# Adaptive layer norm block: the FFN sum of the last half batch split between GpSimd, TensorE and VectorE

**Trace summary.** One profiled execution on the slowest core, in us unless ns is written; L12 is line 12 of the kernel. 1 busy time (PEld: TensorE's weight loads), 2 busy tenths in 40 slices (PEclk: granted clock), 3 DMA queues, 4 the chain that ended last, 5 costly groups with the idle time before them and its releaser, 6 DMA issues. The chain is left out here.

```text
span 184.6 us, 4052 instructions
## 1 busy us (share of the span) xinstructions
PE 174.5 (95%) x1244; PEld 149.2 (81%) x1244; DVE 160.5 (87%) x452; ACT 140.9 (76%) x310; POOL 125.7 (68%) x159
## 2 busy tenths in 40 slices
PE   7999999799999999999999999999999999995982
PEld 7998997798699778986898689877987798863861
DVE  1538567996999999999999999999999989989993
ACT  2093494148999999989998999899989997738940
POOL 4445524829895979996999699969998467445000
PEclk9999999999999999999999999999999999999999
DMA  5971149255530000150011001100110030001016
GB/s 186 340 249 18 18 138 336 106 193 178 147 117 0 5 0 0 57 174 2 2 60 57 0 0 60 59 0 5 57 57 0 4 115 2 0 0 57 4 58 228
DMA packets 13161, 14.25 MB, mean 77 GB/s; under 512 B 2594, under 2 KB 12234, under 8 KB 13012
## 3 DMA queue, kind: packets, MB, share of 16 engines
q1 hardware_dynamic: 11876, 12.68, 21.1%
q10 hardware_dynamic: 1264, 1.32, 2.1%
HBM read 9.76 MB, written 4.24 MB: 76 GB/s over the span
## 5 line engine op out<-in xcount | busy, mean ns | idle before, releaser
L551 ACT ACTIVATE relu<-D,relu_bias_h,w1h 128x256 f32<-128x256 f32 x96 | 48.6, 591 | 1.6 <-PE D L834 1.6
L1085 DVE SCALAR_TENSOR_TENSOR D<-relu,w2h,D 128x256 f32<-128x256 f32 x84 | 40.2, 478 | 0.9
L355 POOL TENSOR_SCALAR xn<-xs,negmean,rstd 128x256 f32<-128x256 f32 x58 | 32.2, 572 | 1.7 <-issue 1.4
L384 POOL TENSOR_TENSOR h_lo<-h_full,h_hi 128x512 fp32r<-128x512 f32 x16 | 20.6, 1288 | 11.4 <-ACT h_hi L501 11.3
L394 POOL TENSOR_TENSOR xs<-xs,y 128x512 f32<-128x512 f32 x15 | 19.3, 1289 | 11.8 <-DVE y L1070 11.8
L1007 DVE BATCH_NORM_STATS2 stat<-xs 128x6 f32<-128x256 f32 x60 | 21.6, 411 | 2.7 <-DMA xs<-L_attn_x 2.7
L347 POOL TENSOR_TENSOR rstd<-veps,minus_half 128x4 f32<-128x4 f32 x15 | 15.4, 1024 | 10.7 <-DVE veps L1019 9.6
L1044 DVE TENSOR_REDUCE negmax<-B 128x1 f32<-128x128 f32 (+3 forms) x31 | 15.0, 483 | 4.3 <-PE B L790 4.0
L508 ACT ACTIVATE probs<-B,negmax 128x128 f32<-128x128 f32 (+3 forms) x31 | 16.7, 537 | 2.2 <-DVE negmax L1044 2.0
L679 PE MATMUL C<-v_hi,pt_hi 128*128 128x256 f32 x80 | 16.0, 298 | 1.9 <-DVE pt_lo L1050 1.8
L1070 DVE SCALAR_TENSOR_TENSOR y<-C,rden,gates 128x256 f32<-128x256 f32 x32 | 13.9, 475 | 2.3 <-DMA gates<-gate_scratch 1.3
(11 more groups left out here) (177 smaller groups left out, 487.4 us busy)
## 6 DMA issues: line engine op xcount, KB each, us to landing
xs<-L_attn_x SPq DMA_DIRECT2D x7, 512.0 KB, 4.0
out<-xs SPq DMA_DIRECT2D x14, 256.0 KB, 2.2
gates<-gate_scratch SPq DMA_DIRECT2D x1, 1792.0 KB, 9.7
bias_all<-bout_scratch SPq DMA_DIRECT2D x1, 768.0 KB, 4.2
wmod_sb<-L_wmod SPq DMA_DIRECT2D x2, 256.0 KB, 3.5
wmod_sb<-L_wmod ACTq DMA_DIRECT2D x2, 256.0 KB, 4.2
wmod_sb<-L_wmod SPq DMA_DIRECT2D x1, 512.0 KB, 6.8
xs<-L_attn_x SPq DMA_DIRECT2D x1, 256.0 KB, 2.9
```

What stands on the lines that cost most here:

```text
L355: pool.tensor_scalar(xn[n][:, i, :], xs[:, b, i, :], negmean[n][:, i:i + 1], rstd[n][:, i:i + 1], ALU.add, ALU.mult).then_inc(xn_p[n], 1)
L384: pool.tensor_tensor(h_lo[:, k, :], h_full[0][:, k, :], f(h_hi[:, k, :]), ALU.subtract).then_inc(h_lo_made, 1)
L551: act.activation(half_unit(u), expand_bank(b, 0)[:, 0:HS], ACT.Relu, bias=relu_bias_h[:, u:u + 1], scale=w1h[:, u:u + 1]).then_inc(relu_a, 1)
L1085: dve.scalar_tensor_tensor(acc[b % 2][:, 0:HS] if u == INNER - 1 else running, half_unit(u), w2h[:, u:u + 1], running, ALU.mult, ALU.add). ...
```

**Old kernel.**

- time, median of 3 runs: 188.18 us (186.31 to 188.57)
- profiled execution: 186.4 us, span 184.6 us
- TensorE products: 174.5 us busy, 95%
- VectorE: 160.5 us, 87%
- ScalarE: 140.9 us, 76%
- GpSimd: 125.7 us, 68%
- granted TensorE clock: 1.0 of full speed

**Task.**

```python
mod = (_silu(c) @ wmod).reshape(B, 6, 1, -1)          # B = 8, D = 256
sa, ca, ga, sb, cb, gb = (mod[:, n] for n in range(6)) # |ga|, |gb| at least 0.25
h = layernorm(x) * (1 + ca) + sa                       # x: 8 x 512 x 256, float32
x = x + ga * causal_attention(h, WQ, WK, WV)           # one head of width 256
h = layernorm(x) * (1 + cb) + sb
s = h @ Win + bin_                                     # width M = 64
r = relu(s[..., None] * W1 + b1)                       # 64 x 16 units
g = (r * W2).sum(-1) + b2                              # the sum that the change moves
x = x + gb * (g @ Wout + bout)
```

**Patch.** For half 1 of batch 7, GpSimd now multiplies and adds terms 0 to 3 (with the bias) into the free buffer `proj`, TensorE sums terms 4 to 7 instead of 0 to 3, and VectorE adds the two sums once. ScalarE's copy of the half-1 sum and VectorE's four adds are gone. On TensorE the sum products of half 1 and output tile 1 change places with `output(B - 2, 0)`.

```diff
+            def end_add(j):                                   # GpSimd
+                total, term = proj[:, 0:HALF * P], proj[:, HALF * P:S]
+                unit = end_relu_sb[j][:, HALF * P:S]
+                pool.wait_ge(end_relu[1], j + 1)
+                if j == 0:
+                    pool.wait_ge(fin_p, B - 3)
+                    pool.tensor_scalar(total, unit, w2c[:, 0:1], b2c[:, 0:1], ALU.mult, ALU.add).then_inc(end_part, 1)
+                    return
+                pool.wait_ge(end_part, 2 * j - 1)
+                pool.tensor_scalar(term, unit, w2c[:, j:j + 1], None, ALU.mult).then_inc(end_part, 1)
+                pool.wait_ge(end_part, 2 * j)
+                pool.tensor_tensor(total, total, term, ALU.add).then_inc(end_part, 1)
...
             gate_wout(B - 1)
+            for j in range(NJ // 2):
+                end_add(j)
...
             end_relus(1, 3)
-            end_copy_sum(0)
+            end_copy_sum()                                     # ScalarE, half 0 only
             end_relus(1, 4)
-            end_copy_sum(1)
...
             def end_sum(h, j):                                 # TensorE
-                last = (NJ, NJ // 2)[h] - 1
+                first = (0, NJ // 2)[h]
...
             for j in range(NJ):
                 end_sum(0, j)
-            for j in range(NJ // 2):
-                end_sum(1, j)
             end_output_tile(0)
+            end_sum(1, NJ - 4)
+            end_output_tile(1)
             output(B - 2, 0)
-            end_output_tile(1)
+            end_sum(1, NJ - 3)
+            end_sum(1, NJ - 2)
+            end_sum(1, NJ - 1)
             output(B - 2, 1)
...
-            def end_accumulate(j):                             # VectorE
-                q = slice(HALF * P, S)
-                a, running = acc[(B - 1) % 2][:, q], C[0][:, 0:HALF * P]
-                dve.wait_ge(end_relu[1], j + 1)
-                dve.wait_ge(end_acc[1], j + 1 - NJ // 2)
-                dve.scalar_tensor_tensor(a if j == NJ - 1 else running, end_relu_sb[j][:, q], w2c[:, j:j + 1],
-                                         a if j == NJ // 2 else running, ALU.mult, ALU.add).then_inc(end_acc[1], 1)
+            def end_join():
+                dve.wait_ge(end_part, NJ - 1)
+                dve.wait_ge(end_sum_pe[1], 1)
+                dve.tensor_tensor(acc[(B - 1) % 2][:, HALF * P:S], C[0][:, 0:HALF * P], proj[:, 0:HALF * P],
+                                  ALU.add).then_inc(end_acc[1], 1)
...
             accumulate(B - 2, 7)
-            end_accumulate(4)
-            end_accumulate(5)
-            end_accumulate(6)
             end_finish(0)
-            end_accumulate(7)
             end_finish(1)
+            end_join()
             finish(B - 2, 0)
```

More of the change, by code:

```diff
@@ L199, in adaln_layer @@
         end_acc = [sem(f"end_acc{h}") for h in range(2)]
+        end_part = sem("end_part")
         end_x2, end_stored_a = sem("end_x2"), sem("end_stored_a")
@@ L622, in end_relus, with end_copy_sum @@
                                scale=w1c[:, j:j + 1]).then_inc(end_relu[h], 1)
[L624 to L629, removed]
+            def end_copy_sum():
+                act.wait_ge(end_sum_pe[0], 1)
+                act.wait_ge(shift_d, 3)
+                act.activation(acc[(B - 1) % 2][:, 0:HALF * P], C[1][:, 0:HALF * P], ACT.Identity,
+                               bias=b2_shift[:, 0:1], scale=1.0).then_inc(end_acc[0], 1)
             def end_store(i):
@@ L942, in end_sum @@
                     pe.wait_ge(w2_diag_p, NJ)
-                last = (NJ, NJ // 2)[h] - 1
+                first = (0, NJ // 2)[h]
                 pe.wait_ge(end_relu[h], j + 1)
                 mm = pe.matmul(C[1 - h][:, 0:HALF * P], w2_diag[:, j, :], end_relu_sb[j][:, HALF * P * h:HALF * P * (h + 1)],
-                               start=(j == 0), stop=(j == last))
-                if j == last:
+                               start=(j == first), stop=(j == NJ - 1))
+                if j == NJ - 1:
                     mm.then_inc(end_sum_pe[h], 1)
@@ L957, in end_output_tile @@
                 if n == 0:
-                    pe.wait_ge(end_acc[h], (1, 1 + NJ // 2)[h])
+                    pe.wait_ge(end_acc[h], 1)
                 dst = (E, SC)[h][n][:, 0:D]
```

**After the run.** Slower: a run takes 0.55% more time than it did.

The changed kernel takes 187.88 us (median of 12 runs, 187.09 to 190.91), beside 187.2 us for the kernel before in the same comparison (186.31 to 189.11). The ratio is 1.0055, 95% interval 1.0031 to 1.0079: about 1.0 us slower (0.6 to 1.5). A second comparison gave 1.0102 (1.0062 to 1.0142), some 1.9 us. The ratios compare only the runs in the usual, faster state, so they are not the quotients of the medians of all runs, which differ by 0.68 us here.

The account below looks back on a forecast made before the run. The prediction took VectorE to bound the last 8 us until 177.19, then TensorE until 181.39. TensorE's net +0.75 us, less perhaps 0.1, gave 188.18 + 0.65 = 188.8 us, between 187.3 and 189.8; within 2% had chance 0.96.

Parts of the forecast that it names:

- TensorE's queue sets the end once VectorE's last batch-6 add is done: Last 8 us: VectorE's batch-6 adds bind until 177.19, then TensorE's products, one behind the other, until 181.39.
- Three products of 0.43 us come in, tile 1's 0.55 us goes out: TensorE behind 177.19: 1.3 us of sum products added, tile 1 moved ahead; net +0.75 us, less perhaps 0.1.
- Tile 0, one product and tile 1 are through by 177.25: TensorE before batch 6's first projection: tile 0 can start at 175.7, and the three take 1.5 us.
- VectorE's four adds of 0.48 us pay nothing: VectorE behind 177.19: the four adds removed stand beside TensorE's products, so taking them away gains nothing.
- The join: VectorE's one add of both sums: about 0.45 us, ending near 180.2, under the projection that runs until 180.8.
- GpSimd's operations take near 0.56 us and are done about 177.2: Seven GpSimd operations, more for adds, with the fourth relu near 174.9; done long before TensorE's sums at 179.7.
- ScalarE's copy is off the path: ScalarE at the end of the kernel: it loses one copy, which was said not to lie on the path.
- VectorE keeps its 0.75 us per batch-6 add beside GpSimd: VectorE's batch-6 adds, until 177.19: each should still take 0.75 us with GpSimd's seven operations running.
- VectorE at half speed: Rival: GpSimd's 4.5 us of operations slow VectorE, moving 177.19 back some 4 us, to 192.6 us; slower: chance 0.03.

**Why the prediction was right.**

The forecast was 188.8 us, between 187.3 and 189.8, with no change by 2%. Measured were 187.88 us and a ratio of 1.0055 (1.0031 to 1.0079) to the kernel before, which took 187.2 us beside it. The forecast added 0.65 us to 188.18 us; the added time came out at 1.0 us (0.6 to 1.5), and at 1.9 us (1.2 to 2.7) in the second comparison. The forecast of the total was 0.9 us too high all the same, as the kernel before took 1.0 us less in twelve runs than the 188.18 us of the first three, from which the forecast started: two errors that partly cancel. The stated range also held 188.18 us, no change at all, so that the total lay in it says little. What bears the prediction out is the mechanism in the traces: its main step was right, and the added time was put too low.

The main cause, shown in the traces: three sum products of TensorE, 1.29 us together, moved from a time in which TensorE had nothing else to do into the stretch behind VectorE's last add of batch 6, where TensorE works without a gap to the last tile. The kernel before ran four such products while tile 0 had to wait anyway (tile 0 began there 0.26 us behind the add that frees its bank, as it does now, so they held nothing up); in the changed kernel TensorE is idle there for 1.62 us, waiting for VectorE's add that frees the bank. With the three late products left out, all else as changed, the ratio to the kernel before was 0.9968 (0.9938 to 0.9998), and from the end of VectorE's last batch-6 add to the start of the last tile's add it took 3.97 us, beside 5.15 us with them and 4.20 us in the kernel before.

Point by point:

- **TensorE's queue sets the end once VectorE's last batch-6 add is done.** Right. Three products added to the kernel before at the same place stood in its chain of waits with their full 1.29 us, and from the first projection of batch 6 to the last tile's add it took 1.18 us more. The measured ratio, 1.0036 (0.9997 to 1.0074), does not decide it. But the kernel before had little slack on its other engine: from 177.19 to 181.39 us VectorE was busy for 3.94 of 4.20 us, so products taken off TensorE alone would probably soon have met VectorE (not tested).
- **Three products of 0.43 us come in, tile 1's 0.55 us goes out: net +0.75 us on TensorE, less 0.1 for a filled pipeline.** Right for what lies behind the start of the first batch-6 projection: from there to the last tile's add it took 4.79 us, beside 4.15 us before, so +0.64 us. The first projection took 0.59 us in place of 0.70.
- **Tile 0, one product and tile 1 are through by 177.25, so that the projection starts on time.** This step was mis-sized. Tile 0 began 0.26 us behind the end of the add that it waits for, not at once, and the three took 1.6 us, not 1.5. The projection started 0.36 us behind VectorE's last add, in place of 0.05 us: +0.31 us that the sum did not have. With tile 1 put back behind the projection the start was on time again (0.04 us), but from VectorE's last batch-6 add to the last tile's add it took 5.49 us in place of 5.15: by the traces tile 1 in front is worth 0.34 us, not 0.55. The times do not confirm it: the ratio to the kernel before was 1.0083 (1.0053 to 1.0114) with tile 1 put back and 1.0102 (1.0062 to 1.0142) for the changed kernel beside it.
- **VectorE's four adds of 0.48 us pay nothing.** Right. They took 0.49, 0.49, 0.49 and 0.47 us and ran beside TensorE's products, which went on without a gap, and the join that replaces them waited 2.04 us for TensorE. The join was forecast to end near 180.2 and ended at 181.03, still under the second projection, which ran until 181.60.
- **GpSimd's operations take near 0.56 us and are done about 177.2.** Mis-sized, and without consequence. Only the first, multiply and add in one, took 0.56 us; the multiplications alone took 0.92 us each and the additions 0.73 us. It was done at 178.94, 1.7 us later than forecast, although the fourth relu came at 174.87, as forecast, and still 1.6 us ahead of the sums. The prediction took the price of a two-operation instruction for one-operation ones.
- **ScalarE's copy is off the path.** Right. With an idle copy of its size put back into the changed kernel the span was 185.7 us, beside 185.8 us.
- **VectorE keeps its 0.75 us per batch-6 add beside GpSimd.** Right. With GpSimd's seven operations alone added to the kernel before, the adds had a mean of 751 ns (747 before), and from the last of them to the last tile's add it took 4.19 us (4.20). The way to a slower kernel that the prediction named, VectorE at half speed, did not occur. (Its 192.6 us was no clean sum either: 4 us more than 188.18 us are 192.2 us, and more than 188.8 us 192.8 us.) The Trainium skill, page "SBUF — State Buffer", section "Who interferes with whom", says that a VectorE instruction with at most one input in SBUF, outside its two-port modes, does not contend with GpSimd. These adds read one input from SBUF and one from PSUM, and the trace agrees: 751 ns with GpSimd at work, 747 ns without.

The account in traces is then 0.64 + 0.31 = 0.95 us behind VectorE's last batch-6 add. That add itself ended 0.39 us later than in the profile of the kernel before, and this is not counted: it was there at the first batch-6 add (166.76 against 166.37 us), ahead of every changed instruction. VectorE waited there for a relu of ScalarE, 0.85 us in place of 0.47, and it waited 0.85 us as well in the kernel before with GpSimd's work added. The median spans agree in the main: 185.9 and 186.25 us in the two sets of runs of the changed kernel, 184.9 us in the 34 runs of the kernel before.

Besides, device time less span is 1.8 us in the runs of the kernel before (34 runs, 1.74 to 1.84) and 2.1 us in those of the changed kernel (12 runs, 1.94 to 2.16): 0.3 us more that no engine row shows. Together 1.25 us, inside the intervals of both comparisons (0.6 to 1.5 us and 1.2 to 2.7 us). What in the change brings the 0.3 us stays open. It is neither GpSimd's work nor three more products (1.8 us with either added to the kernel before), nor tile 1's place (2.1 us with it undone), nor the three late products (2.1 us without them). With an idle ScalarE copy put back into the changed kernel it was 2.0 us (1.75 to 2.13), which settles nothing for ScalarE's part; VectorE's removed adds were not tried. One row of the profiles goes with it: the queue q14, which carries instructions, moved 11 packets in the profiles of the kernel before and of the two made from it, and 10 in those of the changed kernel and of the three made from it. Whether that has to do with the 0.3 us was not tested. Nor does the account close fully: without the three late products it gives 4.20 - 3.97 = 0.23 us less than the kernel before inside the span and 0.3 us more outside it, so a ratio near 1.000, and measured was 0.9968 (0.9938 to 0.9998).

**What to carry to other kernels.**

Work taken from a busy engine pays only if it stood on the path: the four adds taken from VectorE paid nothing, as TensorE was to end last anyway. So ask of each product where in the queue it is put. The same four products were free while TensorE waited for a bank, and three of them cost 1.29 us behind the last wait. Before later terms go to a fast engine and early terms to a slow one, look at which stretch of the fast engine's queue has the gap. And when an item is pulled ahead of a wait to fill a gap, count the time from the end of what it waits for to its start (0.26 us here, for tile 0) and the longer first product (0.36 us in place of 0.12): by the traces, 0.55 us of work pulled forward brought 0.34 us.

**What the runs showed of the hardware that was not expected.**

- GpSimd's multiplication by a column alone, 128 x 256, took 0.92 us, while multiplication and addition in one instruction, same shape and same kind of source (a relu from SBUF), took 0.56 us. The three multiplications, the one combined operation and the additions (0.73 us) repeated within 10 ns in the changed kernel and in the kernel before with this work added. The kernel before shows it too: its one-operation products of 128 x 128 took 0.62 us each, though half as wide as the two-operation normalisations at 0.56 us. The spans of this engine are rough, but the starts bear them out: from the start of a multiplication to that of the addition behind it 1.0 us.
- One place, ahead of the changed instructions, looks as if VectorE and GpSimd slowed each other, and which of them paid differed between profiles (no run tested it). In the profile of the kernel before, VectorE's addition of two tiles from SBUF (128 x 256) took 0.68 us beside two GpSimd normalisations of 0.56 us each. In the five other profiles without a dip of the clock there, it took 0.42 us and one of the normalisations 0.79 to 0.82 us. VectorE's batch-6 adds, which read one tile from SBUF and one from PSUM, showed nothing of the kind.
- The time outside the span moved by 0.3 us with a change that touches only the last 15 us.
